# Attention probabilities transposed on VectorE and by DMA instead of on TensorE

## The chip, the cores and the metric

One Trainium2 chip, all eight of its NeuronCores. Each core runs the same program on two of the sixteen batch rows. The time is the device time of the slowest core in microseconds; the kernel before takes 165.66 us (median of three runs, 165.62 to 165.70).

## The reference

One transformer layer in float32: attention with relative positions, a residual and a layer norm, then a mixture of eight experts (top 2), a residual and a layer norm. B = 16 (two per core), 256 tokens, 128 features, 16 heads of 8.

```python
AC = einsum('bhid,bhjd->bhij', q + u_bias, k)
BD = rel_shift(einsum('bhid,hjd->bhij', q + v_bias, rp))
attn = softmax((AC + BD) * scale, axis=-1)
x = layernorm(x + einsum('bhij,bhjd->bhid', attn, v))
scores = softmax(x @ Wg + bg); top 2 of 8
h = relu(x @ W1[e] + b1[e]);  y[e] = h @ W2[e] + b2[e]
x = layernorm(x + sum over the top 2 of score * y[e])
```

## The kernel before

**Attention** runs in 16 steps (STEPS). A step takes 64 queries, four heads and both batch rows: four tiles of 128 score rows by 256 keys, in two PSUM banks. On the partitions of a tile lie (query, head, batch). Steps alternate between two score slots, banks 0 to 3. Per step:

- PE: `content(s)`, eight matmuls of 256 columns, then `relative(s)`, 32 small float32 matmuls (64 instructions, since each float32 matmul is two), each on a quarter of the array.
- DVE: `row_maxima(s)`, one negated maximum over 128x1024.
- ACT: `take_exps(s)`, four exponentials of 128x256 into `probs`.
- PE again, two steps later (LAG_T = 2): `turn_probs(e)`, eight 128x128 transposes of `probs` into banks 4 and 5, each half of the keys in one bank (L431).
- ACT and DVE: `copy_turned(e)`, one PSUM bank each into `probsT` (L939, L695).

Four steps are a part: 128 queries and eight heads. Once its four steps are in `probsT`, `value_products(part)` multiplies with the values (32 matmuls, L447); the values carry a column of ones, so the softmax's denominator comes out too. ACT copies the result (`copy_heads`), PE transposes it (`turn_heads`), DVE divides (`norm_heads`). The first token half (parts 0 and 1) gets its residual, layer norm and gates while parts 2 and 3 run.

Between steps, PE also projects queries, keys and values, DVE splits queries and keys into high and low parts and spreads the queries of the next two steps (`spread_relative`, L667), POOL spreads the key rows (L273) and makes the low parts of the expert weights (L339), and ACT rounds one expert weight a step (`round_weights`, L950).

**Experts** run in 64 chunks: two token halves, eight experts, four chunks of 128 hidden features. `hidden(n)` is three matmuls (high and low products), `expert_out(m)` three more, six chunks later. What is left of the attention stands between chunks at the indices AT_TURN, AT_VALUES, AT_HEADS and so on: the transposes of step 14 after chunk 1, of step 15 after chunk 4, the value products of part 3 after chunk 8.

**Order.** Every engine's program is written out by hand, with semaphores between them. Each engine and each DMA queue takes its instructions in order. SP issues all loads but two, and the stores. A weight load k from 8 on waits until the raw slot k-8 is free:

```python
for k in range(2 * E):
    slot = k % RAW
    if k >= RAW:
        sp.wait_ge(w_low, k - RAW + 1)
    ...
    sp.dma_start(dst, src).then_inc(raw_loaded[slot], 16)
```

## Time and profile before

| | us |
|---|---|
| median of 3 runs | 165.66 |
| the profiled execution | 165.15 |
| its span on core 3, the slowest | 163.4 |
| span on core 0 | 149.8 |
| PE busy on core 3 | 156.4 |
| DVE, ACT, POOL busy on core 3 | 111.1, 100.7, 73.9 |

The span goes from the first to the last instruction of a core; about 1.7 us of the execution's time lie outside it. Busy time is a union, so an engine with overlapping matmuls is counted once. The attention's last score matmul ends at about 95 us, and the rest of the span is experts, with the last part of the attention in between. The chain that ended last tells which engine's work the end waited for; a group of instructions shows its own busy time, the mean of one, the idle time just ahead of it, and who ended that.

### The profile page before, as it was taken

What the parts mean: (1) busy time and instruction counts of PE and PEld (TensorE: products, weight loads), DVE (VectorE), ACT (ScalarE), POOL (GpSimd) and SP (SyncE); (2) the same over time, 40 slices, a digit from 0 to 9 for tenths busy, and PEclk for the clock granted to TensorE, in tenths of its full rate; (3) what the DMA queues carried; (4) which work ended last, traced back from release to release, by engine and by line L of the source; (5) the groups of instructions that cost most, each with busy time, mean ns of one, the idle gap of its engine ahead of it and who ended that gap; (6) DMA issues with size and microseconds to landing.
All of it is one profiled execution on the core that took longest, in us unless ns stands there. A gap on an engine that the chain in (4) does not pass through costs nothing.

```text
span 163.4 us, 5069 instructions; the slowest of 8 cores (149.7 to 163.4 us)
## 1 busy us (share of the span) xinstructions
PE 156.4 (96%) x2088; PEld 137.4 (84%) x2088; DVE 111.1 (68%) x252; ACT 100.7 (62%) x229; POOL 73.9 (45%) x79
## 2 busy tenths in 40 slices
PE   7999999999999999999999998999999999999970
PEld 7475778688878889889898897999999999999950
DVE  0286959864156362456933699986987999979953
ACT  3299788834535565268953748359667765696620
POOL 8001725373343551633433143754675555766720
PEclk9988888888888888888888888888888888888887
DMA  4895022221020120000000000000000000001001
GB/s 130 194 278 203 4 66 68 64 68 48 20 68 18 51 64 4 6 0 4 0 4 4 0 0 4 2 6 0 0 2 0 4 0 0 4 0 33 3 0 32
DMA packets 7335, 5.95 MB, mean 36 GB/s; under 512 B 656, under 2 KB 6032, under 8 KB 7312
## 3 DMA queue, kind: packets, MB, share of 16 engines
q1 hardware_dynamic: 7024, 5.24, 11.4%
q10 hardware_dynamic: 288, 0.39, 0.9%
q8 instruction: 16, 0.26, 0.7%
q14 instruction: 7, 0.06, 0.1%
HBM read 5.37 MB, written 0.26 MB: 34 GB/s over the span
## 4 chain that ended last, share of the span: by engine, by line
PE 92%; DVE 5%; ACT 0%; issue 0%; DVEq 0%
PE ps L416 21%; PE ps L399 12%; PE ps L431 10%; PE ps L447 5%; PE ps L592 5%; PE ps L595 5%; PE ps L593 5%; PE ps L580 5%; PE ps L578 5%; PE ps L579 5%; PE ps L355 3%; PE ps L602 3%; PE ps L484 2%; PE ps L363 1%; DVE probsT L695 1%; PE ps L459 1%
## 5 line engine op out<-in xcount | busy, mean ns | idle before, releaser
L294 POOL TENSOR_TENSOR h_low<-h_full,h_high 128x256 fp32r<-128x256 f32 x48 | 35.8, 761 | 24.9 <-DVE h_high L844 24.9
L962 ACT ACTIVATE probs<-ps,neg_max 128x256 f32<-128x256 f32 x64 | 25.1, 477 | 25.4 <-DVE neg_max L792 24.4
L1032 ACT ACTIVATE h_full<-ps,small 128x256 f32<-128x256 f32 x64 | 29.5, 476 | 16.2 <-PE ps L580 16.2
L416 PE MATMUL ps<-table,rel_rows 128*32 128x202 f32 (+59 forms) x1024 | 37.8, 307 | 0.0
L416 PEld LDWEIGHTS ps<-table,rel_rows 128*32 128x32 f32 x1024 | 28.2, 122 | 8.6 <-issue 2.9
L792 DVE TENSOR_REDUCE neg_max<-ps 128x4 f32<-128x1024 f32 x15 | 18.4, 1223 | 18.9 <-PE ps L416 18.9
L844 DVE CAST h_high<-h_full 128x256 fp32r<-128x256 f32 x64 | 21.9, 360 | 4.9 <-ACT h_full L1032 4.4
L399 PEld LDWEIGHTS ps<-keys,key_rows 128*128 128x128 f32 x128 | 18.3, 218 | 4.0 <-issue 3.6
L399 PE MATMUL ps<-keys,key_rows 128*128 128x256 f32 x128 | 21.6, 318 | 0.0
L578 PE MATMUL ps<-xh,w1h 128*128 128x256 f32 x64 | 21.0, 329 | 0.0
L339 POOL TENSOR_TENSOR w2l<-raw,w2h 128x512 fp32r<-128x512 f32 x8 | 10.2, 1276 | 23.5 <-ACT w2h L950 23.5
L339 POOL TENSOR_TENSOR w1l<-raw,w1h 128x512 fp32r<-128x512 f32 x8 | 10.5, 1309 | 21.9 <-ACT w1h L950 21.9
L431 PE MATMUL ps<-later,probs 128*128 128x128 f32 x128 | 19.7, 307 | 0.6 <-DVE probsT L695 0.6
L592 PE MATMUL ps<-h_high,w2h 128*128 128x256 f32 x64 | 20.1, 314 | 0.0
L580 PE MATMUL ps<-xh,w1l 128*128 128x256 f32 x64 | 19.5, 304 | 0.0
L579 PE MATMUL ps<-xl,w1h 128*128 128x256 f32 x64 | 19.5, 304 | 0.0
L595 PE MATMUL ps<-h_low,w2h 128*128 128x256 f32 x64 | 19.5, 304 | 0.0
L593 PE MATMUL ps<-h_high,w2l 128*128 128x256 f32 x64 | 19.5, 304 | 0.0
L273 POOL TENSOR_TENSOR key_rows<-q_key,first_in 128x1024 fp32r<-128x1024 f32 x7 | 14.2, 2023 | 11.7 <-DVE q_key L650 11.7
L695 DVE COPY probsT<-ps 128x512 f32<-128x512 f32 x17 | 11.6, 685 | 10.5 <-PE ps L431 10.5
L431 PEld LDWEIGHTS ps<-later,probs 128*128 128x128 f32 x128 | 16.5, 155 | 1.5 <-ACT probs L962 0.8
L592 PEld LDWEIGHTS ps<-h_high,w2h 128*128 128x128 f32 x64 | 14.1, 221 | 0.2 <-issue 0.2
(91 smaller groups left out, 254.5 us busy)
## 6 DMA issues: line engine op xcount, KB each, us to landing
raw<-W_dram SPq DMA_DIRECT2D x16, 256.0 KB, 5.0
table_sb<-table_in_dram SPq DMA_DIRECT2D x1, 320.5 KB, 5.7
wT_sb<-wT_dram ACTq DMA_DIRECT2D x1, 256.0 KB, 3.9
wtok_sb<-w_tok_dram SPq DMA_DIRECT2D x1, 256.0 KB, 8.2
out_dram<-out_sb SPq DMA_DIRECT2D x2, 128.0 KB, 2.1
first_in<-queries_in_dram SPq DMA_DIRECT2D x1, 152.0 KB, 3.7
later<-later_in_dram ACTq DMA_DIRECT2D x1, 128.0 KB, 5.9
small<-small_in_dram SPq DMA_DIRECT2D x1, 28.0 KB, 5.3
```

Of the source, the lines that this page charges most:

```text
L294: return engine.tensor_tensor(h_low[:, n % HBUF, :], h_full[:, n % FBUF, :], h_high[:, n % HBUF, :].bitcast(F32), ALU.subtract)
L399: nc.tensor.matmul(ps[:, bank, cols], rows.rearrange("p i h b -> p (i h b)"), keys[:, sg, k, :], start=k == 0 and t % 2 == 0, stop=False)
L416: last = nc.tensor.matmul(ps[g * STRIP:g * STRIP + n * SR, bank, cols.start + j0:cols.start + j1], lhs, table[:, sg, window:window + j1 - ...
L431: last = nc.tensor.transpose(ps[:, T_BANK + jh, t * P:(t + 1) * P], probs[:, e % 2, t, jh * P:(jh + 1) * P], ident)
L578: nc.tensor.matmul(o, w1h[:, e, part], xh[:, half, :], start=True, stop=False)
L579: nc.tensor.matmul(o, w1h[:, e, part], xl[:, half, :], start=False, stop=False)
L580: nc.tensor.matmul(o, w1l[:, e, part], xh[:, half, :], start=False, stop=True).then_inc(h_done, 1)
L592: nc.tensor.matmul(o, high, h_high[:, m % HBUF, :], start=c == 0, stop=False)
L593: nc.tensor.matmul(o, low, h_high[:, m % HBUF, :], start=False, stop=False)
L595: nc.tensor.matmul(o, high, h_low[:, m % HBUF, :], start=False, stop=c == FC - 1).then_inc(h_used, 1)
L962: last = nc.scalar.activation(probs[:, s % 2, t, :], ps[:, bank, cols], ACT.Exp, bias=neg_max[:, s % 2, t:t + 1], scale=1.0)
L1032: nc.scalar.activation(h_full[:, n % FBUF, :], ps[:, h_bank(n), 0:PTOK], ACT.Relu, bias=b1_sb[:, n % CHUNKS:n % CHUNKS + 1], scale=1.0).th ...
```

## The change

The transposes leave PE. DVE transposes `probs` in 32x32 blocks, one instruction a step, into `turned_sb`: within a quadrant of 32 partitions the key now lies on the partition, but eight blocks of keys lie side by side in each quadrant, while `value_products` needs keys 0 to 127 on partitions 0 to 127. So each block has to change its quadrant. After every two steps (a pair) SP issues 16 DMAs from SBUF to SBUF, one for each source and target quadrant, 64 KB each: 32 partitions, two runs of 1 KB in each.

```diff
-                def copy_turned(e, jh=1):
-                    dve.wait_ge(turned, e + 1)
-                    ...
-                    nc.vector.tensor_copy(probs_view(e, jh), turned_view(jh)).then_inc(copied[jh], 1)
+                def turn_probs(e):
+                    dve.wait_ge(exp_done, e + 1)
+                    if e >= 4:
+                        dve.wait_ge(moved[e // 2 % 2], 16 * STRIPS * STRIPS * (e // 4))
+                    dst = turned_sb[:, e // 2 % 2, :, :, e % 2].rearrange("p c u k -> p c k u")
+                    src = probs[:, e % 2].rearrange("p t (c j) -> p c t j", j=STRIP)
+                    nc.vector.transpose(dst, src).then_inc(turned, 1)
```

```diff
+                def move_turned(pair):
+                    sp.wait_ge(turned, 2 * pair + 2)
+                    if pair >= 2:
+                        sp.wait_ge(pv_done, pair // 2)
+                    for c in range(STRIPS):
+                        for g in range(STRIPS):
+                            src = turned_sb[g * STRIP:(g + 1) * STRIP, pair % 2].rearrange(
+                                "p (h c) u s k -> p c h (u s k)", h=2)[:, c]
+                            dst = probsT[c * STRIP:(c + 1) * STRIP, pair % 2, :, g].rearrange("p h u s k -> p h (u s k)")
+                            sp.dma_start(dst, src).then_inc(moved[pair % 2], 16)
+
+                for k in range(RAW):
+                    load_weights(k)
+                for pair in range(PAIRS):
+                    for k in range(RAW + 2 * pair, min(RAW + 2 * pair + 2, 2 * E)):
+                        load_weights(k)
+                    move_turned(pair)
```

PE's `turn_probs` and ACT's `copy_turned` are gone. On PE:

```diff
-                    for keys_copied in copied:
-                        pe.wait_ge(keys_copied, (part + 1) * PART_STEPS)
+                    for pair_moved in moved:
+                        pe.wait_ge(pair_moved, 16 * STRIPS * STRIPS * (part + 1))
...
-                    if s >= 2:
-                        pe.wait_ge(exp_done, s - 1)
+                    if s >= S_SLOTS:
+                        pe.wait_ge(exp_done, s - S_SLOTS + 1)
...
+                    if s - 1 in VALUES_AT:
+                        turn_heads(VALUES_AT[s - 1])
...
+                    if s in VALUES_AT:
+                        if VALUES_AT[s] == 0:
+                            pe.wait_ge(v_copied, 1)
+                        value_products(VALUES_AT[s])
```

Banks 4 and 5 are free of transposes, so there are three score slots (banks 0 to 5), and the experts' banks change with them. The value products of parts 0 and 1 stand at the end of steps 7 and 11, those of parts 2 and 3 behind the hidden matmuls of chunks 3 and 16, and what follows from them moves along:

```diff
-        Y_BANK, YT_BANK, XT_BANK = (3, 5), 4, 7
-        FIRST_H_BANK, BETWEEN_H_BANK, H_BANK = (0, 1, 6), (0, 1, 2), (0, 1, 2, 6)
-        ALL_BANKS_FROM = 12
+        Y_BANK, YT_BANK, XT_BANK = (0, 1), 5, 7
+        BETWEEN_H_BANK, H_BANK = (2, 3, 4), (2, 3, 4, 6)
+        ALL_BANKS_FROM = 20
...
-        AT_TURN, AT_VALUES, AT_HEADS, AT_RESIDUAL, AT_ROOT, AT_NORMALISE = 4, 8, 10, 11, 14, 17
-        AT_XT, AT_SPLIT, AT_LOGITS, AT_EXP = 22, 24, 27, 28
+        AT_EXPS, AT_TURN = 1, 5
+        AT_VALUES, AT_COPY, AT_HEADS, AT_NORM = {3: 2, 16: 3}, {4: 2, 17: 3}, {6: 2, 19: 3}, {7: 2, 20: 3}
+        AT_RESIDUAL, AT_ROOT, AT_NORMALISE = 20, 22, 25
+        AT_XT, AT_SPLIT, AT_LOGITS, AT_EXP = 28, 29, 31, 33
```

Within a tile the query order on the partitions changes too, which the host takes back when it lays out its inputs and outputs.

SP's queue before, from its first weight load to its end (`raw` is the slot of an expert weight, and the shape is what one DMA moves):

```order
L313 DMA raw<-W_dram 128x512 x8
L313 DMA raw<-W_dram 128x4x128 x8
L317 DMA out_dram<-out_sb 128x2x128 x2
L297 UNCONDITIONAL_BRANCH
```

and now, with the same beginning:

```order
L311 DMA raw<-W_dram 128x512 x8
L311 DMA raw<-W_dram 128x4x128 x2
L324 DMA probsT<-turned_sb 32x2x256 x16
L311 DMA raw<-W_dram 128x4x128 x2
L324 DMA probsT<-turned_sb 32x2x256 x16
L311 DMA raw<-W_dram 128x4x128 x2
L324 DMA probsT<-turned_sb 32x2x256 x16
L311 DMA raw<-W_dram 128x4x128 x2
L324 DMA probsT<-turned_sb 32x2x256 x80
L335 DMA out_dram<-out_sb 128x2x128 x2
```

The last eight weight loads stand between the moves, two ahead of each of the first four pairs.

DVE before, from the copy ahead of the maximum of step 7 to the one ahead of that of step 9:

```order
L695 COPY probsT<-ps 128x8x64
L792 TENSOR_REDUCE neg_max<-ps 128x4
L701 RECIPROCAL recip<-ps 128x16
L706 TENSOR_TENSOR attn<-ps,recip 128x2x64
L695 COPY probsT<-ps 128x8x64
L792 TENSOR_REDUCE neg_max<-ps 128x4
L667 TENSOR_TENSOR rel_rows<-q_rel,first_in 128x1024
L695 COPY probsT<-ps 128x8x64
```

and now, from the maximum of step 7 to the transpose behind that of step 9:

```order
L796 TENSOR_REDUCE neg_max<-ps 128x4
L699 STREAM_TRANSPOSE turned_sb<-probs 128x8x16x8
L705 RECIPROCAL recip<-ps 128x16
L710 TENSOR_TENSOR attn<-ps,recip 128x2x64
L796 TENSOR_REDUCE neg_max<-ps 128x4
L699 STREAM_TRANSPOSE turned_sb<-probs 128x8x16x8
L668 TENSOR_TENSOR rel_rows<-q_rel,first_in 128x1024
L796 TENSOR_REDUCE neg_max<-ps 128x4
L699 STREAM_TRANSPOSE turned_sb<-probs 128x8x16x8
```

The copy stood ahead of each maximum and waited for PE; the transpose stands behind it and belongs to the step before (the three are of steps 6, 7 and 8).

## Rows read from the trace of the kernel before

**Rows 1.** the list of cores: us from first to last instruction, granted TensorE clock.
```profile
core 0: 149.8 us, clock 0.992
...
core 3: 163.4 us, clock 0.823
```

**Rows 2.** the page, sections 1 and 4: busy time by engine, chain by engine.
```profile
PE 156.4 (96%) x2088; PEld 137.4 (84%) x2088; DVE 111.1 (68%) x252; ACT 100.7 (62%) x229; POOL 73.9 (45%) x79
...
PE 92%; DVE 5%; ACT 0%; issue 0%; DVEq 0%
```

**Rows 3.** the chain of waits of core 3, its head: shares by line.
```profile
by line: PE ps L416 21.0%; PE ps L399 11.8%; PE ps L431 10.1%; PE ps L447 5.5%; PE ps L592 5.4%; PE ps L595 5.2%; PE ps L593 5.2%; PE ps L580 4.8%; PE ps L578 4.8%; PE ps L579 4.8%; PE ps L355 2.9%; PE ps L602 2.7%; PE ps L484 2.3%; PE ps L
```

**Rows 4.** groups by line: busy us, mean ns | idle before, releaser.
```profile
L695 DVE COPY probsT<-ps 128x512 f32<-128x512 f32 x17 | 11.6, 685 | 10.5 <-PE ps L431 10.5
...
L939 ACT COPY probsT<-ps 128x512 f32<-128x512 f32 x15 | 9.0, 600 | 4.6 <-PE ps L431 4.5
...
L792 DVE TENSOR_REDUCE neg_max<-ps 128x4 f32<-128x1024 f32 x15 | 18.4, 1223 | 18.9 <-PE ps L416 18.9
...
L962 ACT ACTIVATE probs<-ps,neg_max 128x256 f32<-128x256 f32 x64 | 25.1, 477 | 25.4 <-DVE neg_max L792 24.4 <-DVE neg_max L799 1.0
```

**Rows 5.** timeline of PE, 98.9 to 100 us: start, length, engine, line, operation.
```profile
99.37 0.85 PE L431 MATMUL ps<-later,probs 128*128 128x128 f32 x5 [0.65 <-DVE probsT L695]
```

**Rows 6.** the chain of waits in order of time: start us, us, what.
```profile
34.16 1.29 PE ps L386 x8
...
41.11 2.24 PE ps L447 x64
...
51.48 0.68 PE ps L459 x4
...
56.54 1.29 PE ps L399 x8
...
57.83 1.05 PE ps L431 x8
...
58.88 2.32 PE ps L416 x58
...
82.56 0.42 PE ps L466 x2
...
89.75 0.63 PE ps L477 x4
```

**Rows 7.** timelines of ACT (48 to 50 us) and DVE (48.1 to 49 us).
```profile
48.23 1.57 ACT L962 ACTIVATE probs<-ps,neg_max 128x256 f32<-128x256 f32 x4 [2.57 <-DVE neg_max L792]
49.68 0.64 ACT L950 CAST w1h<-raw 128x512 fp32r<-128x512 f32 x1
...
48.12 1.22 DVE L667 TENSOR_TENSOR rel_rows<-q_rel,first_in 128x1024 f32<-128x1024 f32 x1
```

**Rows 8.** timeline of SP's queue, 0 to 20 us: start us, us, issue.
```profile
0.74 0.39 SPq L300 DMA_DIRECT2D first_in<-queries_in_dram  x1
1.19 0.42 SPq L301 DMA_DIRECT2D table_sb<-table_in_dram  x1
...
3.34 7.55 SPq L313 DMA_DIRECT2D raw<-W_dram  x8
```

**Rows 9.** the issues of lines 313 and 317: duration min/median/max, time to landing.
```profile
L313 SPq DMA_DIRECT2D raw<-W_dram x16: 367/404/1813, 3.3 to 56.3; - x16
...
L317 SPq DMA_DIRECT2D out_dram<-out_sb x2: 384/386/388, 149.7 to 161.1; - x2
...
DMA to landing us min/median/max: 1.9/2.1/2.4
```

**Rows 10.** 57 to 59 us: busy time by engine, PE clock, DMA share, GB/s.
```profile
57.00:59.00 2.00, 2.00 (x19) 1.76 (x21) 2.00 (x2) 1.14 (x4) 1.22 (x1) 0.81 0.54 126
```

**Rows 11.** the chain's first piece.
```profile
1.06 3.78 PE ps L484 x16
```

**Rows 12.** 1 to 5 us, the columns of rows 10.
```profile
1.00:5.00 4.00, 3.94 (x20) 3.69 (x24) 0.00 (x1) 1.49 (x2) 3.10 (x3) 1.00 0.74 183
```

More of the change, by code:

```diff
@@ L50 @@
 STEPS = PARTS * PART_STEPS
-LAG_T = 2
+PAIRS = STEPS // 2
+BLOCKS = L // STRIP
+VALUES_AT = {7: 0, 11: 1}
 VW = 32
@@ L122, in attention_moe_kernel @@
         probs = alloc("probs", [P, 2, ST, L])
-        probsT = alloc("probsT", [P, 2, HB, P])
+        turned_sb = alloc("turned_sb", [P, 2, BLOCKS, SR, 2, TI])
+        probsT = alloc("probsT", [P, 2, 2, STRIPS, SR, 2, TI])
         o_sb = alloc("o_sb", [P, QUADS, P])
@@ L258, in weight_parts @@
             return (w1h, w1l) if k < E else (w2h, w2l), e
-        def turned_view(jh):
-            return ps[:, T_BANK + jh, :].rearrange("p (i u) -> p u i", u=SR)
-        def probs_view(e, jh):
-            sg, first = scores_at(e)[2:]
-            units = slice(sg % (SG // HG) * SR, (sg % (SG // HG) + 1) * SR)
-            return probsT[:, jh, units, first:first + STEP_Q]
         def spread_keys(engine, rows, first, end):
@@ L277, in h_bank @@
         def h_bank(n):
-            banks = FIRST_H_BANK if n < 3 else BETWEEN_H_BANK if n < ALL_BANKS_FROM else H_BANK
+            banks = BETWEEN_H_BANK if n < ALL_BANKS_FROM else H_BANK
             return banks[n % len(banks)]
@@ L304, in _, with load_weights @@
                 sp.dma_start(bg_sb[:], bg.partition_broadcast(P)).then_inc(more_loaded, 16)
-                for k in range(2 * E):
+                def load_weights(k):
                     slot = k % RAW
@@ L448, in value_products @@
                                     ps[g * STRIP:(g + 1) * STRIP, O_BANK, q * P:(q + 1) * P],
-                                    values[:, 2 * b + jh, hg * HH + h, :], probsT[:, jh, h * NB + b, :],
+                                    values[:, 2 * b + jh, hg * HH + h, :],
+                                    probsT[:, hh, jh, :, g * NB + b].rearrange("p r s k -> p r (s k)"),
                                     start=jh == 0, stop=jh == 1)
@@ L932, in _ @@
                 copy_tables(0)
-                def copy_turned(e):
-                    act.wait_ge(turned, e + 1)
-                    if e >= PART_STEPS and e % PART_STEPS == 0:
-                        act.wait_ge(pv_done, e // PART_STEPS)
-                    nc.scalar.copy(probs_view(e, 0), turned_view(0)).then_inc(copied[0], 1)
                 def copy_heads(part):
@@ L1103 @@
     r = run_bass_kernel_spmd(nc, in_maps, core_ids=list(range(NCORES)))
-    results = np.stack([r.results[c]["out_dram"] for c in range(NCORES)]).reshape(NCORES, PASSES, NB, P, D)
-    return np.ascontiguousarray(results.swapaxes(1, 2)).reshape(B_ALL, L, D)
+    results = np.stack([r.results[c]["out_dram"] for c in range(NCORES)])
+    results = results.reshape(NCORES, PASSES, NB, STRIPS, P // TI, PACK, D).transpose(0, 2, 1, 4, 3, 5, 6)
+    return np.ascontiguousarray(results).reshape(B_ALL, L, D)
```

134 lines of the change are left out of this document (48 added, 86 removed).

## The prediction

> **What bounds the kernel now.** I read the list of cores first. Core 3 takes 163.4 us at a mean granted TensorE clock of 0.823, core 0 149.8 us at 0.992 [rows 1]; four cores are of each kind. The slower four set the time, so all numbers below are from core 3. The page then shows PE busy for 156.4 of 163.4 us; DVE has 68%, ACT 62%, POOL 45% [rows 2]. The chain that ended last is 92% PE, and its third largest part is the line of the transposes, L431 [rows 2, 3]. The groups by line agree from the other side: ahead of its exponentials ACT waits 24.4 us for the row maxima, and ahead of the maxima DVE waits 18.9 us for scores [rows 4], while the only place in the trace where PE waits for the attention's other engines costs 0.65 us [rows 5]. So in the attention a PE instruction that goes is time that goes, until something else is late. The question is what.
>
> **What goes.** The 128 transposes of L431 are 10.1% of the chain, 16.5 us [rows 3]; 16 blocks of eight at 1.05 us each give 16.8 [rows 6]. I take 16.5, and the 0.65 us wait ahead of the last block goes too [rows 5]: 17.15 us. The 17 PSUM copies on DVE (11.6 us) and 15 on ACT (9.0 us) go as well [rows 4]; both engines wait for PE, so that alone is worth nothing.
>
> **What DVE gets.** Sixteen transposes of 128x1024 from SBUF to SBUF. The trace has none. The nearest rows of that size are the maximum over 128x1024 (1.22 us) and the product into rel_rows (1.22 us) [rows 4, 7]; the lower end is one copy of 512, 0.69 us, the upper end two passes, 2 x 1.22 = 2.44 us. I take 1.2. Two steps then cost DVE 2 x 1.22 + 2 x 1.2 + 1.22 = 6.1 us. A step on PE becomes 1.29 (content) + 2.29 (relative) = 3.58 us [rows 6], two are 7.2 us, and DVE keeps up.
>
> **The third score slot.** Step s now waits for the exponentials of s-3. They end 1.22 + 1.57 = 2.8 us after their scores [rows 4, 7]; PE comes back two steps, 7.2 us, later. No wait. In the expert part three banks instead of four return after three chunks of 0.8 us, against 0.48 us for an ACT operation of that size [rows 4, 6]. Nothing.
>
> **What SP gets.** This is the new thing. 128 DMAs of 64 KB are issued one after another by one engine. At the start one issue follows another after 0.45 us, of which 0.39 are the issue [rows 8]; the weight loads take a median of 0.404 (least 0.367) and the output stores 0.386 us to issue [rows 9], and 0.05 lie between two. I take 0.44 us for one: 7.0 us a pair of steps, 14.1 us for the two pairs of a part. Could the data be slower? A 512 B-row weight load of 256 KB kept a mean share of 0.54 of the 16 DMA engines busy for 2 us [rows 10], so 64 KB needs about 0.27 us of all 16: less than an issue. Landing: the 128 KB store took 2.1 us from its issue [rows 9]; I take 1.6 us from the end of the last one's issue. Bounds for one DMA: 0.42 us below (0.367 + 0.05) and 0.94 above, the pace of the first eight weight loads when the queue is full (7.55 us for eight) [rows 8], though each of those has four times the bytes.
>
> Where this meets PE, in order (T7 is the end of step 7's relative part):
> - values(0): T7 was 51.48; six transpose blocks (6.3 us) and the value products (2.24) come off ahead of it: 42.9 us [rows 6]. Pair 1 is turned at step 4, whose scores ended at 34.16: 34.16 - 3.15 + 1.22 + 1.2 = 33.4; plus 7.0 and 1.6 it has landed at 42.0. No wait, 0.9 us to spare. (Pair 0's moves can begin at 25.3, after the like sum for step 2, and two weight loads of 0.44 stand between the pairs.)
> - heads(0), heads(1): now one content behind the value products (2.24 + 1.29 = 3.5 us after T7), while ACT has exponentials (2.8), a rounding (0.64) and the copy (0.6) to do, 4.0 us [rows 4, 7]. About 0.6 us each with the hand-overs: 1.2.
> - values(1): pairs 2 and 3 may not overwrite probsT before pv_done, so SP's work starts behind values(0): 14.1 + two weight loads 0.9 + 1.6 = 16.6 us. PE has 4 x 3.58 + 0.68 + 0.6 = 15.6. Wait 1.0.
> - values(2) at chunk 3: SP 14.1 + 1.6 = 15.7; PE 14.3 + 0.7 + 0.6 + 0.42 (tokens) + 0.63 (logits) + 4 chunks x 0.4 = 18.3 [rows 6]. No wait. (Three matmuls at 0.133 make 0.4.)
> - values(3) at chunk 16: pairs 6 and 7 wait for values(2): again 15.7. PE has 13 hidden and 10 output chunks, 23 x 0.4, + 0.68 (heads) + 0.26 (an expert's transposes, two eighths of 1.05) = 10.1. **Wait 5.6 us**, the largest.
>
> Queued behind the waiting SP instructions are the weight loads 10 to 15. The last two stand behind the moves of pair 2, which end at T7 + 2.24 + 7.0 = 52 us; they are rounded at steps 14 and 15, seven steps after T7, over 15 us later. DVE's transpose of step 8 waits for pair 2, landed at T7 + 2.24 + 7.0 + 1.6 = 10.8 us, and reaches that point at 2.24 + 0.68 + 0.6 + 7.2 + 1.2 = 11.9. That of step 10 waits for pair 3 (10.8 + 0.9 + 7.0 = 18.7) and reaches it at 19.0. Both are in time, the second barely; a late one holds up the next step's maximum, and two further steps cover that.
>
> **The clock.** A wait of 5.6 us may cost more than itself. The first 16 matmuls after the idle start took 3.78 us, 236 ns each; the same shape later, at a granted 0.81, took 1.29 / 8 = 161 ns [rows 6, 11]. So a cold restart costs 16 x 0.075 = 1.2 us, the lower level's pace (1.2 GHz), although the trace gives a granted clock of 1.00 there [rows 12]. I can't tell whether 5.6 us is idle enough; I charge half, 0.6. The Trainium skill (TensorE: Matmul & The Clock Gate, Part 1) says that an idle array falls back to half rate and work releases it. By that rule the full 1.2 us would be due, and the time 157.5.
>
> **Sum**, against the profiled execution (165.15 us; span 163.4): -17.15 + 1.2 + 1.0 + 5.6 + 0.6 = -8.75, so 156.4. The median is 0.5 us above that execution: **156.9 us**. Each 0.01 us more per DMA costs 0.64 us (values(1) and values(3)).
>
> **Rivals.**
> - *One DMA takes longer than its issue* (the slow side). Reads and writes lie in 32 partitions each, which no transfer before does, and 16 small ones queue. At a pace d the waits of the four blocks are 32d - 15.1, 32d - 13.1, 32d - 16.7 and 32d - 8.5 where positive. At 0.54 us they are 2.2 + 4.2 + 0.6 + 8.8 = 15.8, nothing is won and from there on it is slower; at 0.6 they are 23.4 and the time is 165.66 - 17.15 + 1.8 + 23.4 = 174. For it: 0.54 is only a fifth above my value. Against: the 0.27 us above. Chance 14% beyond 0.54, 12% for 0.47 to 0.54 (159 to 166 us). At the upper bound 0.94 they are 67 us and the time is about 217 us. The Trainium skill (DMA: Bandwidth & Descriptors, Bandwidth) calls transfers under 64 KB dominated by their descriptors and lists 0.95 us of DMA time for one of 64 KB. If that held for each in a row, the time would be the 217 us too; no row here is of a lone 64 KB transfer, and overlap would hide it. 3 of the 14% are for that.
> - *DVE's transpose takes two passes* (2.44 us). Two steps cost DVE 8.5 us against 7.2: 1.3 us more in each of about seven pairs, less the 1.0 us wait that it covers: 156.9 + 8.1 = 165. Only the lack of a row speaks for it. 6%, half of it slower than before.
> - *SP doesn't matter*: PE stays the bound, 165.66 - 17.15 + 1.2 = 149.7 us. It needs a DMA every 0.26 us, and no issue took less than 0.367. 3%. A milder form, 5%: the waits let the throttled cores have more than 0.81, as cores 0 and 1 have throughout, for 150 to 154 us.
>
> **How the numbers follow.** Main case 60%, 154.5 to 159 us. Faster by over 0.2% (about what this measurement tells from nothing): 60 + 11 + 8 + 2 = 81%; slower 14 + 3 = 17%; within it 2%. With 153.5 to 166.5 us the range leaves out about 14% above and 5% below.
>
> **What would show it.** L431 and both PSUM copies gone; a transpose of about 1.2 us on DVE; on SP 16 issues in 7 us; PE waiting about 1 us at the second and 5 to 6 us at the fourth block of value products, for a DMA into probsT, and hardly elsewhere. It is wrong if the wait at the fourth is under 3 us (a faster queue), if the first block waits (a slower one), or if PE waits for exponentials (DVE too slow).

## The result, and the profile after

The changed kernel takes **196.24 us** (median of 10 executions, 195.72 to 196.67), the kernel before 165.68 (165.56 to 166.06, also 10): a ratio of **1.185, 95% interval 1.182 to 1.187**. The prediction said 156.9 us, and gave 217 us only as a far bound. The error is 39.3 us. The profiled execution took 195.97 us; its slowest core has a span of 194.2.

One thing must be known to read the times: in some executions TensorE's granted clock is about 0.82 on some or all cores (called throttled below), in others about 0.99 on every core, on the same chip from one execution to the next, and that alone moves the kernel before between 165.1 to 166.1 us and 152.0 to 152.8 (one execution lay between, at 160.8). The ratio above is of the kernel before throttled; beside a kernel before at 152.5 us the changed kernel took 195.6, a ratio of 1.284 (experiment 4).

The list of cores, page and chain of the changed kernel, as in [rows 1 to 3]:

```profile
core 0: 189.9 us, clock 0.888
...
core 3: 194.2 us, clock 0.781
```
```profile
PE 145.8 (75%) x1960; PEld 125.6 (65%) x1960; DVE 125.4 (65%) x251; ACT 92.6 (48%) x214; POOL 75.9 (39%) x79
...
PEclk9988888888568887558885768855578888899997
...
PE 28%; SPq 21%; issue 20%; DVE 15%; ACT 7%; DMA 6%; POOL 0%; DVEq 0%; ACTq 0%
SPq L324 21%; PE ps L454 7%; PE ps L434 6%; DVE h_high L841 3%; DMA probsT<-turned_sb 3%; DMA table_sb<-table_in_dram 3%; PE ps L417 3%; ACT table L912 2%; ACT h_full L1015 2%; DVE turned_sb L699 2%; DVE x_sb L853 2%; PE ps L582 2%; PE ps L
```

PE was 92% of the chain and is 28%. A queue that stood nowhere in the chain before, SPq with line 324, has 21%: the 128 moves. "issue 20%" is time for which the profile shows no releaser; most of it lies ahead of the value products, as the next view tells. The list of PE's waits (line, releaser, total us, times, longest) begins:

```profile
PE ps L454 <- issue: 25.3, 3, 11.7
PE ps L454 <- DMA probsT<-turned_sb: 7.5, 1, 7.5
PE ps L485 <- DVE xl L746: 2.8, 2, 2.0
```

The same four blocks in PE's timeline (start, length, what; idle time before them in brackets):

```profile
51.98 3.64 PE L454 MATMUL ps<-probsT,values 128*32 128x128 f32 x64 [7.54 <-DMA probsT<-turned_sb]
82.98 3.60 PE L454 MATMUL ps<-probsT,values 128*32 128x128 f32 x64 [11.64 <-issue]
110.30 3.59 PE L454 MATMUL ps<-probsT,values 128*32 128x128 f32 x64 [1.91 <-issue]
136.32 3.64 PE L454 MATMUL ps<-probsT,values 128*32 128x128 f32 x64 [11.72 <-issue]
```

The waits are 7.54 + 11.64 + 1.91 + 11.72 = 32.8 us. Each block itself takes 3.6 us; in the timeline of the kernel before each took 2.31:

```profile
41.04 2.31 PE L447 MATMUL ps<-probsT,values 128*32 128x128 f32 x64
```

Why the waits? The timeline of SP's queue after (start, length, issues), to set beside [rows 8]:

```profile
26.82 11.43 SPq L324 DMA_DIRECT2D probsT<-turned_sb  x16
38.29 1.16 SPq L311 DMA_DIRECT2D raw<-W_dram  x2
39.50 10.87 SPq L324 DMA_DIRECT2D probsT<-turned_sb  x16
50.41 1.16 SPq L311 DMA_DIRECT2D raw<-W_dram  x2
55.74 11.26 SPq L324 DMA_DIRECT2D probsT<-turned_sb  x16
```

Sixteen moves take 10.9 to 11.4 us, **0.70 us each**, where the sum had 0.44. The line of the moves (issue time min/median/max in ns) and their landing, to set beside [rows 9]:

```profile
L324 SPq DMA_DIRECT2D probsT<-turned_sb x128: 585/586/2040, 26.8 to 134.2; - x128
...
DMA to landing us min/median/max: 2.0/2.0/3.7
```

The load of a weight took 0.404 us to issue in the kernel before (the median), a move takes 0.586, about 0.05 lies between two, and now and then one takes 1 to 2 us. The weight loads in this queue are slower than they were, too:

```profile
L311 SPq DMA_DIRECT2D raw<-W_dram x16: 378/560/1432, 3.1 to 67.7; - x16
```

The six that stand behind moves take 0.54 to 0.57 us each. In the kernel before the last eight, with nothing ahead of them in the queue, took 0.37 to 0.38. So what stands ahead in the queue counts, and not only where the data comes from and goes.

The moves land promptly, and the DMA engines aren't full. In two stretches in which SP's queue runs without a gap (window, its length, TensorE's granted clock, DMA share, GB/s):

```profile
40.00:50.00 10.00, 0.78 0.55 142
56.00:67.00 11.00, 0.81 0.36 86
```

The first has the data of two weight loads in it; with moves alone the share is 0.36. Two windows around late blocks of value products (window, its length, PE's busy time and instructions, granted clock, DMA share, GB/s):

```profile
50.00:56.00 6.00, 4.02 (x67) 0.52 0.46 115
...
130.00:140.00 10.00, 3.68 (x65) 0.50 0.26 63
```

They show what a wait does to the clock: the blocks behind it ran at a granted 0.52 and 0.50, the lower level (1.2 GHz). And the new instruction on DVE, its transpose, takes 2.0 us and is itself held up 23 us by moves that haven't freed turned_sb (line, count, busy and mean, idle before and releaser):

```profile
L699 DVE STREAM_TRANSPOSE turned_sb<-probs 128x1024 f32<-128x1024 f32 x16 | 32.3, 2017 | 23.0 <-DMA probsT<-turned_sb 23.0
```

### The profile page after: what moved, and what is told of

Same layout as the page of the kernel before. It is cut to its first block, busy times and chain, and to the rows that moved or that the text cites. A ratio compares the mean times of both kernels' runs of the same rounds, so it can differ in the third digit from the quotient of the medians.

```text
span 194.2 us, 4919 instructions; the slowest of 8 cores (189.9 to 194.2 us)
## 1 busy us (share of the span) xinstructions
PE 145.8 (75%) x1960; PEld 125.6 (65%) x1960; DVE 125.4 (65%) x251; ACT 92.6 (48%) x214; POOL 75.9 (39%) x79
## 4 chain that ended last, share of the span: by engine, by line
PE 28%; SPq 21%; issue 20%; DVE 15%; ACT 7%; DMA 6%; POOL 0%; DVEq 0%; ACTq 0%
SPq L324 21%; PE ps L454 7%; PE ps L434 6%; DVE h_high L841 3%; DMA probsT<-turned_sb 3%; DMA table_sb<-table_in_dram 3%; PE ps L417 3%; ACT table L912 2%; ACT h_full L1015 2%; DVE turned_sb L699 2%; DVE x_sb L853 2%; PE ps L582 2%; PE ps L602 1%; PE ps L583 1%; PE ps L599 1%
## 5 line engine op out<-in xcount | busy, mean ns | idle before, releaser
L291 POOL TENSOR_TENSOR h_low<-h_full,h_high 128x256 fp32r<-128x256 f32 x48 | 35.0, 747 | 45.0 <-DVE h_high L841 45.0
L699 DVE STREAM_TRANSPOSE turned_sb<-probs 128x1024 f32<-128x1024 f32 x16 | 32.3, 2017 | 23.0 <-DMA probsT<-turned_sb 23.0
L454 PE MATMUL ps<-probsT,values 128*32 128x128 f32 x256 | 14.5, 419 | 32.8 <-issue 25.3
L434 PE MATMUL ps<-table,rel_rows 128*32 128x18 f32 (+59 forms) x1024 | 38.7, 311 | 0.0
L454 PEld LDWEIGHTS ps<-probsT,values 128*32 128x32 f32 x256 | 12.9, 172 | 33.5 <-issue 33.5
L434 PEld LDWEIGHTS ps<-table,rel_rows 128*32 128x32 f32 x1024 | 28.7, 124 | 8.1 <-issue 0.9
L357 POOL TENSOR_TENSOR w2l<-raw,w2h 128x512 fp32r<-128x512 f32 x8 | 11.5, 1442 | 39.9 <-ACT w2h L938 39.9
L841 DVE CAST h_high<-h_full 128x256 fp32r<-128x256 f32 x64 | 20.6, 347 | 6.9 <-ACT h_full L1015 5.4
L417 PE MATMUL ps<-keys,key_rows 128*128 128x256 f32 x128 | 21.5, 317 | 2.4 <-issue 1.2
L417 PEld LDWEIGHTS ps<-keys,key_rows 128*128 128x128 f32 x128 | 18.3, 218 | 7.4 <-issue 6.1
L853 DVE SCALAR_TENSOR_TENSOR x_sb<-ps,gate,x_sb 128x128 f32<-128x128 f32 x32 | 9.6, 341 | 15.1 <-PE ps L609 15.1
L270 POOL TENSOR_TENSOR key_rows<-q_key,first_in 128x1024 fp32r<-128x1024 f32 x7 | 14.2, 2022 | 11.7 <-DVE q_key L651 11.7
L357 POOL TENSOR_TENSOR w1l<-raw,w1h 128x512 fp32r<-128x512 f32 x8 | 11.9, 1482 | 14.9 <-ACT w1h L938 14.9
## 6 DMA issues: line engine op xcount, KB each, us to landing
first_in<-queries_in_dram SPq DMA_DIRECT2D x1, 152.0 KB, 3.3
```

The costliest lines, as they stand in the source:

```text
L291: return engine.tensor_tensor(h_low[:, n % HBUF, :], h_full[:, n % FBUF, :], h_high[:, n % HBUF, :].bitcast(F32), ALU.subtract)
L357: nc.gpsimd.tensor_tensor(low[:, e, :], raw[:, k % RAW, :], high[:, e, :].bitcast(F32), ALU.subtract).then_inc(w_low, 1)
L417: nc.tensor.matmul(ps[:, bank, cols], rows.rearrange("p i h b -> p (i h b)"), keys[:, sg, k, :], start=k == 0 and t % 2 == 0, stop=False)
L434: last = nc.tensor.matmul(ps[g * STRIP:g * STRIP + n * SR, bank, cols.start + j0:cols.start + j1], lhs, table[:, sg, window:window + j1 - ...
L454: last = nc.tensor.matmul(ps[g * STRIP:(g + 1) * STRIP, O_BANK, q * P:(q + 1) * P], values[:, 2 * b + jh, hg * HH + h, :], probsT[:, hh, j ...
L699: nc.vector.transpose(dst, src).then_inc(turned, 1)
```

## The experiments

In the quoted texts the letters of the theories are explained where they stand.

**1. What an issue costs, measured by itself.** At the end of the kernel before's loads, SP issues groups of DMAs between scratch areas, DVE five operations.

```diff
+ for c in range(STRIPS):
+     for g in range(STRIPS):
+         sp.dma_start(dst, src).then_inc(probed[1], 16)
...
+ for k in range(8):
+     sp.dma_start(dst_s[:, k * 128:(k + 1) * 128], src_s[:, k * 128:(k + 1) * 128]).then_inc(probed[3], 16)
...
+ for k in range(8):
+     sp.dma_start(dst_s[:, k * 128:(k + 1) * 128], W1[k, :, 0:128]).then_inc(probed[7], 16)
...
+ nc.vector.transpose(dst_s_of[:, 0:1024], flat_v[:, 0:1024]).then_inc(probed[8], 1)
```

> The kernel before, unchanged, with DMAs added on SP once its weight loads are out (SP is idle there) and five DVE instructions added behind the last output, which only measure. Theory A (an SP issue costs what its form costs, not what the data costs): the 16 DMAs of 32x2x256 issue about 0.70 us apart here too, with nobody waiting for them, and so do 32x512 and the tiny 32x16 (1/32 of the bytes), while 128x128 with the same 64 KB issues at about 0.45. Theory B (any SBUF-to-SBUF DMA is slow to issue): 128x128 and 128x512 from SBUF to SBUF are at 0.70 too, and only the loads from DRAM at 0.45. Theory C (the data sets the pace, through the few ports of 32 partitions): the tiny ones are at 0.45, the 32-partition ones of 64 KB at 0.70. For DVE: if the strided output makes the transpose cost 2.0 us, the one with a plain output takes about 1.1 us; if the transpose itself costs 2 ns an element, all three take 2.0 us, and the plain copy takes under 1.2 us. PE's program is the one before, so the span stays near 163.4 us but for the DVE instructions at its end.

Measured (157.18 us with the probes, at a clock of 0.97). SP's timeline, the probes in the order of the list:

```profile
60.91 12.50 SPq L325 DMA_DIRECT2D scratch<-scratch  x16
74.85 5.87 SPq L330 DMA_DIRECT2D scratch<-scratch  x8
83.25 5.03 SPq L333 DMA_DIRECT2D scratch<-scratch  x8
89.61 2.41 SPq L336 DMA_DIRECT2D scratch<-scratch  x4
...
105.67 5.00 SPq L344 DMA_DIRECT2D scratch<-scratch  x8
112.03 5.47 SPq L347 DMA_DIRECT2D scratch<-W_dram  x8
```

The moves' own form takes 12.5 / 16 = 0.78 us with two long ones in it; 128 partitions of 512 B without a change of partition 0.63 (L333), four times those bytes 0.60 (L336), 32 partitions of 64 B, a thirty-second of a move's bytes, 0.63 (L344). The median issues are 0.597, 0.602, 0.604 and 0.590 us. For DMAs one behind another neither bytes nor partitions nor the change of quadrant matter: **in a row from SBUF to SBUF an issue holds SP about 0.6 us**. (The first of the four on L336, with nothing ahead of it, took 0.465.) From DRAM, the last row (a median of 0.430):

```profile
L347 SPq DMA_DIRECT2D scratch<-W_dram x8: 328/430/1957, 112.0 to 117.1; - x8
```

DVE's timeline has the transpose three times, with a plain output, the change's and one in runs of 128, then the last two as copies:

```profile
148.79 1.24 DVE L928 STREAM_TRANSPOSE scratch<-values 128x1024 f32<-128x1024 f32 x1
150.06 1.91 DVE L930 STREAM_TRANSPOSE scratch<-values 128x1024 f32<-128x1024 f32 x1
152.00 1.25 DVE L933 STREAM_TRANSPOSE scratch<-values 128x1024 f32<-128x1024 f32 x1
```

The 1.2 us of the prediction is right for a plain output. The change writes strides, for 0.7 us more.

**2. One move instead of sixteen.** The same bytes in one DMA of 1 MB a pair, without the change of quadrant (so another output).

```diff
- for c in range(STRIPS):
-     for g in range(STRIPS):
-         src = turned_sb[g * STRIP:(g + 1) * STRIP, pair % 2]...
+ src = turned_sb[:, pair % 2].rearrange("p (h c) u s k -> p h (c u s k)", h=2)
+ dst = probsT[:, pair % 2].rearrange("p h g u s k -> p h (g u s k)")
+ sp.dma_start(dst, src).then_inc(moved[pair % 2], 16)
```

> The changed kernel with one DMA of 128 partitions (1 MB) for each pair of steps in place of 16 of 64 KB: the same bytes, the same waits, but the blocks stay in their quadrants, so the values are multiplied with the wrong keys. Theory A (the number of issues is the cost): SP needs 0.5 us a pair, the data 16 x 0.27 = 4.3 us and 2 us to land, no block of value products waits over 1 us, and the time is about 160 us, held by DVE's 2.0 us transposes. Theory C (the bytes through the ports are the cost): 1 MB takes as long as before, about 11 us a pair, and the time stays above 185 us.

Measured: 159.93 us (159.77 to 160.01) beside 165.7 before, throttled. 36 us of the 196 go, although the bytes stay and each DMA now needs 4.7 us to land. The waits at the value products are gone, and they take 2.3 us again, as the groups by line say:

```profile
L451 PE MATMUL ps<-probsT,values 128*32 128x128 f32 x256 | 9.3, 306 | 0.0
```

An issue that stands alone is shorter here too, in SP's timeline:

```profile
36.30 0.47 SPq L321 DMA_DIRECT2D probsT<-turned_sb  x1
```

So the 128 issues in their rows cost the 36 us. But 160 isn't the 149.7 that the sum gives without any wait for SP: a second error, taken up in 9 to 11.

**3. One move, a copy in place of the transpose.**

```diff
- nc.vector.transpose(dst, src).then_inc(turned, 1)
+ nc.vector.tensor_copy(dst, src).then_inc(turned, 1)
```

> As e2_one_move, and DVE copies the 128x1024 probabilities where it transposed them, so they are not transposed at all. If the transposes' 2.0 us were the other half of the miss, this is some 6 us faster than e2_one_move, about 154 us (a copy of at most 1.2 us is hidden behind PE's 3.6 us steps). If DVE wasn't the bound in e2_one_move, the two are equal.

Measured: 164.03 us (163.67 to 164.65), slower than with the transpose, where less was expected. The copies took 1.57 us on average and 3.0 at most, where the probe's took 1.13, and the mean clock was 0.805 instead of 0.82; neither has a cause that I can show. This run decides nothing.

**4. How many issues are too many?** 8 and 12 moves a pair, same bytes and runs, without the change of quadrant (another output), beside the changed kernel on the same chip. The diff is that of 8; for 12 the rows are 0 to 63, 64 to 95 and 96 to 127.

```diff
  for c in range(STRIPS):
-     for g in range(STRIPS):
+     for rows in (slice(0, P // 2), slice(P // 2, P)):
```

> The changed kernel with 8 moves per pair instead of 16, of 64 partitions each instead of 32: the same bytes in the same runs of 1 KB, but no change of quadrant, so the output isn't the reference's. Theory B: a stage has two pairs between two value products, so 16 issues of 0.70 us, 11.3 us, under the 15.4 us that the four steps take: the waits ahead of the value products go but for the last one (2 to 3 us), and the time is 160 to 165. Rival (the loss is in proportion to the issues: 1 move gave 160 and 16 gave 196): 177.

> The same with 12 moves per pair (of 64, 32 and 32 partitions), the same bytes, no change of quadrant. Theory B: 24 issues between two value products, 17 us against 15.4: small waits (2, 4 and 8 us at the first, second and fourth), 168 to 174. Rival in proportion: 186.

> The changed kernel as it is, beside the others on the same chip, since the granted clock differs from chip to chip (0.82 and 0.98 for the kernel before). If the waits set its time, 194 to 198 at either clock, while the kernel before moves between 152 and 166.

Measured: **1 move 158.9 (unthrottled, from 11; 159.9 throttled), 8 moves 160.3 (159.8 to 161.0, unthrottled), 12 moves 177.4 (176.5 to 178.3), 16 moves 195.6 (194.5 to 196.7)**. The first eight cost 1.5 us together. Between 8 and 12 each of the 32 issues more (4 in each of 8 pairs) costs 17.1 / 32 = 0.53 us, between 12 and 16 it is 18.2 / 32 = 0.57. A proportional cost (177 at 8) is out. Twelve came 3 us above the range: its waits in PE's timeline are 3.2, 4.1, 1.4 and 7.1 us, near the 2, 4, 0 and 8 expected, but three of its blocks took 3.64 us behind them, which the expectation left out. The changed kernel hardly depends on the throttling: of these four executions the two with 0.88 to 0.90 on all cores took 194.5 and 195.6 us, the two with some cores at 0.77 took 195.6 and 196.7. What stands on its path is SP. (The clock changes between executions on this one chip, not only from chip to chip as the text on record has it.)

**5. A shorter transpose, the queue as it is.** The blocks are laid out so that the transposes write 128 elements in a run; the result is unchanged. (The value products then read every eighth element, not every fourth as the text on record has it.)

```diff
- turned_sb = alloc("turned_sb", [P, 2, BLOCKS, SR, 2, TI])
+ turned_sb = alloc("turned_sb", [P, 2, BLOCKS, 2, TI, SR])
- probsT = alloc("probsT", [P, 2, 2, STRIPS, SR, 2, TI])
+ probsT = alloc("probsT", [P, 2, 2, STRIPS, 2, TI, SR])
- dst = turned_sb[:, e // 2 % 2, :, :, e % 2].rearrange("p c u k -> p c k u")
+ dst = turned_sb[:, e // 2 % 2, :, e % 2]
```

> The changed kernel with nothing altered but the order inside a block of the turned probabilities (u innermost), so that VectorE's 32x32 transposes write without a stride; the 16 moves per pair keep their bytes and their runs, the value products read with a stride of four elements. Theory B (SyncE's issue of the moves, 0.70 us each, sets the pace): the transposes fall from 2.02 to 1.25 us, 12 us of VectorE's time go, and the time falls only by 0.5 to 2 us from 196.2, to about 195; the idle time of VectorE ahead of its transposes grows by about as much. Rival C (VectorE's longer transposes carry a large part of the loss, since they stand ahead of the pair's moves and the next row's maximum): 7 us or more gone, 184 to 189.

Measured: 197.08 us (196.17 to 197.89), against 195.6 and 196.2. The row of the transposes:

```profile
L699 DVE STREAM_TRANSPOSE turned_sb<-probs 128x1024 f32<-128x1024 f32 x16 | 19.8, 1236 | 29.5 <-DMA probsT<-turned_sb 29.5
```

12.5 us of DVE's work went, and the idle time ahead of it rose from 23.0 to 29.5: an engine that waits for the queue gains nothing. Not even the 0.5 to 2 us came: the value products took 3.93 us each, where the changed kernel's late blocks took 3.6, for a reason found in 9.

**6. Through DRAM with 6 transfers instead of 16.** The output is unchanged.

```diff
+ for h in range(2):
+     sp.dma_start(bounce[pair % 2, :, h].rearrange("c q x -> q c x"), src[:, h]).then_inc(bounced, 16)
+ sp.wait_ge(bounced, 32 * (pair + 1))
+ for c in range(STRIPS):
+     sp.dma_start(probsT[c * STRIP:(c + 1) * STRIP, pair % 2]..., bounce[pair % 2, c]...)
```

> The changed kernel with each pair's 16 moves replaced by 2 that write the turned blocks to DRAM and 4 that read them back into their quadrants: the same result, the same bytes twice, 6 issues instead of 16, but the second four wait until the first two have landed. Theory B: SyncE is held for a pair by 6 issues of 0.43 to 0.7 us (about 3.5 us) and one landing of 3 to 5 us, 7 to 9 us in all instead of 11.3, and the time falls to 163 to 172. Rival A (bytes or the DMA engines set the pace): twice the bytes, so 196 or more.

> Both of the two edits before: through DRAM in 6 transfers, and transposes written without a stride. Theory B: 160 to 170, 1 to 4 us under the kernel that goes through DRAM alone, since VectorE now stands on the path more often than behind SyncE.

Measured: 204.59 (203.02 to 205.56) and with the layout of 5 206.19 us (205.62 to 206.96), where 163 to 172 and 160 to 170 were expected. The issues were short, medians of 0.51 us to DRAM and 0.45 from it; the transfers weren't. A pair in SP's timeline, and the median landings of the two kinds (KB each, us):

```profile
37.70 2.15 SPq L323 DMA_DIRECT2D bounce<-turned_sb  x2
47.98 1.79 SPq L326 DMA_DIRECT2D probsT<-bounce  x4
```
```profile
bounce<-turned_sb SPq DMA_DIRECT2D x16, 512.0 KB, 7.1
probsT<-bounce SPq DMA_DIRECT2D x32, 256.0 KB, 5.0
```

The write needs 7.1 us where 3 to 5 were assumed, so SP is held 12 us for this pair again. I had taken too little for half a megabyte in runs of 1 KB. It isn't proof of the rival (that bytes pace the changed kernel): 4 excludes that.

**7. Two and three engines issue.** All results unchanged. First SP 8 and ACT 8; then SP 8, ACT 4, POOL 4, with the layout of 5 and with the change's own.

```diff
+ def move_some(engine, pair, quadrants):
+     engine.wait_ge(turned, 2 * pair + 2)
+     ...
+ move_some(sp, pair, (0, 1))      # in SP's stream
+ move_some(act, pair, (2,))       # behind ScalarE's exponentials
+ move_some(pool, pair, (3,))      # behind GpSimd's low parts
```

> The changed kernel with each pair's 16 moves issued by two engines: SyncE the 8 into the first two quadrants, ScalarE the 8 into the other two, in its own stream after its exponentials; the result and the bytes stay. Theory B (each issue holds the engine that issues it for about 0.6 us, and nothing behind it is the limit): SyncE is held for 5.5 us per pair instead of 11.3, the waits ahead of the value products (7.5, 11.6, 1.9, 12) shrink to a few us, but ScalarE carries 64 issues, some 40 us, of its own, so the exponentials come late; in all 165 to 180, against 196 with one queue. Rival D (something shared behind the queues paces the moves, the DMA engines or their descriptors): 16 moves still take 11 us a pair, and the time stays over 190.

> The changed kernel, result unchanged, with transposes written without a stride and each pair's 16 moves issued by three engines: SyncE 8, ScalarE 4, GpSimd 4. Theory B: SyncE is held 5.5 us a pair, ScalarE 2.5, GpSimd something between 2.5 and 5 (no row shows an issue of its), all under the 7.2 us that TensorE takes for two steps; 158 to 170. If the 16 moves were paced by something the queues share, 190 or more; two queues gave 188.9, with ScalarE's own work pushed back by its 8 issues.

> The kernel with three issuing engines (SyncE 8, ScalarE 4, GpSimd 4 of the 16 moves), now with the changed kernel's own layout: transposes written with a stride (2.0 us instead of 1.25), value products reading neighbouring elements (2.0 instead of 3.9). The result is unchanged. Against 175.7 with the other layout: TensorE gets 7.8 us back, VectorE 12.5 us more; the waits for GpSimd's and SyncE's moves stay. 170 to 178; over 180 would say that VectorE stands on the path between turning and moving, under 168 that the value products do.

Measured: two engines **188.9** (187.9 to 190.0), three 175.7 (173.3 to 177.4, clocks 0.95 to 0.98 in the profiled execution) and with the change's layout 178.9 (178.4 to 179.5, 0.78 on most cores; between these two the clock differs as well as the layout, so the 3 us can't be split). With two, SP's sixteen became eight in 5.1 to 5.7 us while ACT issued its own; the two lines of issues (ns min/median/max):

```profile
L283 SPq DMA_DIRECT2D probsT<-turned_sb x64: 585/597/1863, 27.6 to 124.6; - x64
```
```profile
L283 ACTq DMA_DIRECT2D probsT<-turned_sb x64: 593/626/1817, 27.6 to 124.9; - x64
```

The queues don't share the limit: each engine pays its own 0.6 us, at the same time, and the value products waited 0.7 us in all. But the time came 9 us above my range. ACT does nothing else while it issues, as one operation behind eight issues shows in its timeline:

```profile
44.67 0.59 ACT L986 COPY values<-ps 128x512 f32<-128x512 f32 x1 [5.48 <-issue]
```

From there the wait spreads: PE waits 9.3 us for ACT's h_full, 6.9 for DVE's xl, 6.6 for rel_rows, 5.0 for o_sb. The wait moved from one queue to several engines. The forms with three engines missed their ranges as well, by 5.7 us above 170 and 0.9 above 178: with 8 + 4 + 4 moves PE's longest wait, 6.5 us, is for DVE's xl, and 4.6 us are still for moves. GpSimd's issue, which no row had shown, takes 0.533 us.

**8. Every other pair by DVE, the rest by PE as before.** The output is unchanged; steps e with e % 4 < 2 go by DVE and the moves, two score slots, values at the ends of steps 7, 11 and 15. The second form has the layout of 5 for the moved half.

```diff
+ def by_dma(e):
+     return e % 4 < 2
- if s >= LAG_T:
+ if s >= LAG_T and not by_dma(s - LAG_T):
      turn_probs(s - LAG_T)
```

> A mixture, with the reference's result: of each part's four steps, the first two go by DVE and 16 DMAs, the last two by PE's transposes and the two PSUM copies, with two score slots. SP then issues 64 DMAs, 11.2 us for each part of about 17 us, and the value products stand at the end of steps 7, 11 and 15 and at chunk 16. Theory A: PE loses 8 blocks of 1.05 us (8.4), the handover of the heads costs 1 to 2 us, DVE has 2 x 2.0 + 2 x 0.69 + 4 x 1.21 + 2 x 1.2 = 12.6 us a part and is not the bound: 157 to 161 us, faster than before. If a lone issue is slower in company, or the last part's DMAs (behind value products 2, needed at chunk 16) come late, 161 to 166 us.

> The kernel in which only every other pair of steps goes by VectorE and the 16 moves (the other pairs go by TensorE, as before), now with the transposes written without a stride. 8 transposes get 0.75 us shorter, 6 us of VectorE in all; in the profile of the form with stride TensorE waited about 4 us in the steps' loop and VectorE was busy for most of it. Expected 161 to 163.5 (164.0 with the stride, 165.7 before).

Measured: the first 163.96 us throttled (three executions; 159.39 unthrottled, one), beside 165.7 and 152.1 before; the second 159.61 us (159.36 to 162.09) beside 152.5, unthrottled, so that it can't be set against its range, which was made for the throttled clock. Half the moves fit under the steps: in the first no block of value products waits. It takes 1.0% less than the kernel before where PE is throttled, a small difference on one chip, and 4.8% more where it isn't; the second takes 4.7% more there. No version with the reference's output was below the kernel before unthrottled.

**9. What is left without the queue: DVE?** Eight moves with the layout of 5 (another output).

```diff
- turned_sb = alloc("turned_sb", [P, 2, BLOCKS, SR, 2, TI])
+ turned_sb = alloc("turned_sb", [P, 2, BLOCKS, 2, TI, SR])
```

> The kernel with 8 moves per pair (same bytes, no change of quadrant, so the output isn't the reference's) and transposes written without a stride. With 8 moves the time was 160.3 us at a granted clock of 0.98 and with 1 move 159.9 at 0.82: something other than TensorE and the queue holds it there. Theory E: VectorE does; it was busy 65.7 of 73 us in the attention, and 12.5 us of its transposes go, most of them ahead of scores, so 153 to 156 us at 0.98, 154 to 157 at 0.82. Rival F (waits between stages hold it, the last value products and the expert stage's own chain): within 2 us of 160.3.

Measured: 162.28 us (161.38 to 163.16) against 160.3, unthrottled. The theory seemed to fall. But one block of value products in PE's timeline, and the clock granted in it (window, busy times of five engines, clock, DMA share, GB/s):

```profile
64.36 3.91 PE L453 MATMUL ps<-probsT,values 128*32 128x128 f32 x64 [2.46 <-issue]
```
```profile
64.40:68.20 3.80, 3.80 (x64) 2.28 (x65) 1.21 (x2) 2.08 (x5) 1.60 (x2) 1.00 0.02 4
```

The kernel of 4 with eight moves has the same block at

```profile
63.50 1.95 PE L453 MATMUL ps<-probsT,values 128*32 128x128 f32 x64 [1.61 <-issue]
```

At a granted clock of 1.00 the matmuls took twice as long because their moving operand is read with a stride of eight elements (in 10, which changes this read alone, three blocks take 2.29 to 2.31 us at 0.81). The Trainium skill (SBUF — State Buffer, Door 1: The DMA port swizzle) says that SBUF is read in lines of 16 bytes and that a stride costs nothing only up to four fp32 elements; the trace, which has a stride of eight alone, agrees: 3.91 against 1.95 us. So the edit took 12.5 us from DVE and put about 4 x 1.95 = 7.8 us on PE, and the test was spoilt. In 5 the late blocks ran at the lower clock already, so the stride added only 0.3 us to each, 1.2 in all.

**10. The same without the strided read** (other elements are read, so another output).

```diff
- probsT[:, hh, jh, :, :, :, g * NB + b],
+ probsT[:, hh, jh].rearrange("p g s k u -> p (g s k u)")[:, P * (g * NB + b):P * (g * NB + b) + P],
```

> The kernel with 8 moves and transposes written without a stride, whose value products now read 128 neighbouring elements instead of every eighth (the wrong ones: with 8 moves the output isn't the reference's anyway). In the kernel ahead of it each block of value products took 3.91 us, at a granted clock of 1.00 too, against 1.96 with neighbouring elements. Theory G (the stride of eight only moved the cost, 12.5 us off VectorE and 4 x 1.95 = 7.8 us onto TensorE): the blocks take 2.0 us, 2.8 after a wait, and the time falls from 162.3 to 153 to 156. Rival F (VectorE isn't what holds the kernel once the queue doesn't): 158 or more.

Measured: 161.46 us (160.35 to 161.63), throttled this time (0.81). That lies in F's range, but it is inconclusive again, since the kernel of 4 with eight moves had run unthrottled: PE is busy 143.9 us here and 130.0 there. The last block of values also waits 3.3 us and then takes 3.64 (2.33 and 2.80 there).

**11. One move, no stride, beside one move with the stride** on the same chip, unthrottled. The edit is that of 9 and 10 on the kernel of 2; the second is the kernel of 2 itself.

```diff
- dst = turned_sb[:, e // 2 % 2, :, :, e % 2].rearrange("p c u k -> p c k u")
+ dst = turned_sb[:, e // 2 % 2, :, e % 2]
```

> One move of 1 MB per pair, transposes written without a stride, value products reading neighbouring elements (no change of quadrant, and the elements read are others, so the output isn't the reference's): neither the issues nor the stride are left. Theory G (VectorE's 2.0 us transposes, where 1.2 was forecast, cost the rest of the waits ahead of the score and head products, 6.5 us in the kernel with one move and the stride): 154 to 157, against 159.9 with the stride. Rival F (they cost nothing that ends late): 159 to 161.

> The kernel with one move of 1 MB per pair and the strided transposes once more, beside the one without a stride on the same chip: 159.5 to 160.5 whatever clock is granted.

Measured: **154.15 us (153.77 to 155.77) against 158.86 (158.69 to 162.16)**. The rows of the score products' content part, first without, then with the stride (PE's idle time before them at the end):

```profile
L414 PE MATMUL ps<-keys,key_rows 128*128 128x256 f32 x128 | 19.8, 298 | 2.9 <-DVE rel_rows L665 2.3 <-issue 0.6
```
```profile
L414 PE MATMUL ps<-keys,key_rows 128*128 128x256 f32 x128 | 19.5, 295 | 5.0 <-DVE rel_rows L665 2.3 <-issue 1.6 <-ACT probs L947 1.2
```

The value products read neighbouring elements in both and take the same time. So 0.8 us more in each of 16 transposes costs 4.7 us of the kernel; 2.1 of them are idle time ahead of this line, the rest is spread over small waits. (The kernel with the stride took 1.1 us less than throttled, just below its range of 159.5 to 160.5.) The third score slot, which I had costed at "no wait", does wait for the probabilities once DVE is that late.

## Why the prediction was wrong

**The frame held.** PE did bound the kernel before, its 128 transposes and the 32 copies are gone, SP's moves did become the thing that PE waits for, at the places named, for data of two pairs that can't start before the values ahead of them. Put the measured 0.70 into the four waits 32d - 15.1, - 13.1, - 16.7 and - 8.5: 7.3, 9.3, 5.7 and 13.9, in all 36.2 us; the trace has 7.5, 11.6, 1.9 and 11.7, 32.8. The third is shorter because PE took 21.8 us from the end of the second block to it and not 18.3, of which 2.8 are waits ahead of L417 and the logits (L485). The fourth is shorter because its 32 moves took 20.8 us, 0.65 each. The sign that I had set down for a slower queue, a wait ahead of the first block, came.

**The step that failed** is "I take 0.44 us for one", under "What SP gets". The two rows behind it [rows 8, 9] are loads from DRAM and stores to it. A move between two places in SBUF was in none of them, and the step's lower bound, 0.42, was fitted to loads too. It measured 0.70 (0.586 issue + 0.05 + the odd long one). Even the loads did not keep their 0.404 in this queue, but took 0.54 to 0.57 behind moves. The turning point, 0.54 or 8.6 us a pair, I called "only a fifth above my value" and still gave 14% to all beyond. It was itself too high: 8 moves held SP 5.2 us and gave 160.3, 12 held it 9.0 and gave 177.4; between them the 165.7 of before lies at some 9.3 moves, about 6.5 us a pair, or 0.4 for sixteen. That is an estimate by a straight line, at mixed clocks; by it the change would have lost a little even at the pace that I assumed. The rival's argument, that reads and writes in 32 partitions are slow, was wrong as well: in a row partitions and bytes don't matter (1). The bound of 0.27 us, by which the DMA engines aren't the limit, was right (a share of 0.36 at a pace of 0.70 is 0.25), and was no reason for a fast issue. By my own rule of 0.64 us per 0.01, 0.26 us more make 16.6; beyond the turning point all four blocks wait, and it becomes 26.2 us (32.8 against the 6.6 of the sum).

**DVE's transpose at 1.2 us** was right for a plain output (1.24) and wrong for the change's, 2.02. Both lay within the bounds 0.69 to 2.44. Behind the queue it is hidden (5); in a kernel without the queue's limit it costs 4.7 us (11). The rival "two passes" had priced 1.24 us more at 8.1 us; 0.8 us more would be 5.2 by that, close.

**The clock at 0.6 us.** Four blocks took 3.64 + 3.60 + 3.59 + 3.64 = 14.5 us instead of 4 x 2.31 = 9.2, so 5.2 us. My price for one cold restart, 1.2 us, is what each shows (1.3); I had one such wait and half a price, there are four, and the block behind the wait of 1.9 us shows it too. (With eight moves the block behind 2.33 us took 2.80, only a part of it.) By the rule of the Trainium skill (TensorE: Matmul & The Clock Gate, Part 1) that an idle array falls to half rate, the full price was due; the trace agrees, with granted clocks of 0.50 and 0.52.

**The saving** of 16.5 us in PE's work was too high. In the kernel with one move, at the same clock, PE's busy time is 142.3 us, 14.1 below the 156.4 of [rows 2], so 2.4 less than the chain's share of L431 promised. Why isn't shown; that neighbouring matmuls overlap less once the transposes are gone is my guess. The 0.65 us wait did go.

**Heads 1.2 us.** In the changed kernel PE waits 0.3 us there; in the kernel with one move it is 2.6 us.

**The sum again**, by spans: PE's busy time fell 10.6 us (156.4 to 145.8), its idle time rose 41.4 (7.0 to 48.4), together +30.8, and 163.4 + 30.8 = 194.2. Of the 39.3 us of error 26.2 are the waits, 4.6 the clock and 2.4 the saving. The rest, about 6, isn't one thing: outside the four blocks PE's idle time rose by 8.6 us (7.0 to 15.6), in small waits ahead of L485 (2.8), L417 (2.4), L404, L474 and others, where the sum had 0.55 (1.2 for the heads less 0.65), and PE's other work took some 2 us less than these terms leave. The rival that was costed for this case was short as well: at 0.70 its formula gives about 186 us.

**What stays open.** Why some issues take 1 to 2 us (one or two in sixteen; they make 0.63 into 0.70 and more). Why an issue within SBUF takes 0.15 to 0.2 us more than one from DRAM when each stands behind its own kind, why it takes 0.47 alone, and why a load takes 0.17 us more behind moves: what in the queue holds the engine is not shown. Why the copy was no faster than the transpose (3). And the kernel with one move and no stride still takes 154.2 us unthrottled, 2 us above the kernel before: relief for PE pays only where PE is throttled, and there the plain form with one move wasn't run.

## What to carry to other kernels

Price a DMA's issue on its engine from a row of the same direction and of as many in a row, and count issues, not bytes: here 8 a pair cost 1.5 us and 16 cost 36. The turning point can be estimated beforehand from the time between two points where the buffers come free; here the estimate, 8.6 us a pair, was a third above the 6.5 that the runs point to. A forecast whose main term lies within a fifth of its turning point is a coin toss, and its chances and range must say so. A layout that writes without a stride moves the stride to its reader: look at both ends.

## What the runs showed of the hardware

- DMAs from SBUF to SBUF in a row hold SyncE for 0.59 to 0.60 us each, whether they carry 2 KB or 256 KB, in 32 partitions or 128; one of 1 MB in 128 partitions with nothing ahead of it 0.47. A load from DRAM takes 0.37 alone, 0.43 to 0.45 behind its own kind and 0.54 to 0.57 behind moves; a store to DRAM 0.39 to 0.51. ScalarE's move takes 0.62 to 0.63, GpSimd's 0.53 us, and with three engines issuing SyncE's still takes 0.60.
- A fp32 32x32 transpose of 128x1024 takes DVE 1.24 us with runs of 128 elements or a plain output and 1.91 to 2.06 with the strided one.
- 64 matmuls with 128 moving columns of fp32 take 1.95 us at a granted 1.00, 2.31 at 0.81, 3.6 after a wait at 0.50, and 3.91 to 3.93 at 1.00 and at 0.50 alike when the moving operand has a stride of eight elements.
- The throttling moves the kernel before by 13.5 us (165.6 and 152.1), the kernel with one move by 1.1 (159.9 and 158.9), the changed kernel by about 1 (195.6 and 196.7 against 194.5 and 195.6 on one chip).
